# A deep-interaction recommender tower: the paced gathers wait for the lookup banks from the third gather on

## The edit

The third gather no longer waits for the five banks of high digits but for the first bank of lookups; the fourth to seventh wait for the second to fifth bank, and the eighth for nothing. Nothing else differs. `EAGER` is 2, `SMALL` 17, and `PICKS` has five entries.

```diff
                 for f in gathers(n):
 
-                    if f - SMALL == EAGER:
-                        pool.wait_ge(hi_full, HI_BANKS)
-                    if 0 < f - SMALL - EAGER <= len(PICKS):
-                        pool.wait_ge(pick_full, f - SMALL - EAGER)
+                    if 0 <= f - SMALL - EAGER < len(PICKS):
+                        pool.wait_ge(pick_full, f - SMALL - EAGER + 1)
                     nc.gpsimd.indirect_dma_start(raw[:, f, :], None, tables[f - SMALL],
                                                  bass.IndirectOffsetOnAxis(ids_sb[:, f:f + 1], 0)
                                                  ).then_inc(gathered[n], 16)
```

## The program it belongs to

```python
e = jnp.stack([tbl_0[ids[:, 0]], ..., tbl_38[ids[:, 38]]], axis=1)    # 1024 x 39 x 16
# in _L0_rec_ref(e, W0, W1):
x, outs = x_emb, []
for W in (W0, W1):
    inter = (x[:, :, None, :] * x_emb[:, None, :, :]).reshape(B, x.shape[1] * F, D)
    x = jnp.einsum('bid,hi->bhd', inter, W)
    outs.append(x.sum(axis=-1))
z = jnp.concatenate(outs, axis=-1)
h = jnp.concatenate([z, dense_ctx], axis=1)
h = jnp.maximum(h @ W_top1 + b_top1, 0.0)
h = jnp.maximum(h @ W_top2 + b_top2, 0.0)
y = h @ W_top3
```

## Where the time went without the edit

| | |
|---|---|
| time, median of 3 runs | 95.1 us (94.95 to 95.11) |
| profiled execution: its own time, its span | 95.78 us, 93.7 us |
| spans of the 8 cores in it | 91.3 to 93.7 us; cores 0 and 1 have 93.6 and 93.7 |
| busy: PE, DVE, POOL, ACT | 80%, 54%, 45%, 39% of the span |
| chain that ended last, largest shares | PE 43%, POOL 21%, DVE 17% |
| largest line of that chain | the gathers on POOL (line 287), 20% |

### Profiler output for the unedited kernel

The page is one execution under the profiler, slowest core; times in us unless marked ns, Lnnn a source line. Parts: engine busy times, 40 slices in busy tenths (PEclk is TensorE's granted clock), DMA queues, the critical chain, the costliest instruction groups (busy, mean ns, idle before and its releaser), DMA issues.

```text
span 93.7 us, 1178 instructions; the slowest of 8 cores (91.3 to 93.7 us)
## 1 busy us (share of the span) xinstructions
PE 75.0 (80%) x447; PEld 55.0 (59%) x447; DVE 50.7 (54%) x79; ACT 36.4 (39%) x71; POOL 41.9 (45%) x48
## 2 busy tenths in 40 slices
PE   4959900029109998999999999989999989999981
PEld 1258900028003346637888887656487869999970
DVE  5377997264001000547799599999975971000231
ACT  5108000431001012379584888988756361000220
POOL 0267745787778840035687879994200000000000
PEclk9999996555555699999999999999999999999999
DMA  1995497100011000067989700000000000000000
GB/s 39 145 209 196 65 277 302 33 7 4 7 7 14 7 7 0 0 144 263 381 266 328 276 26 3 7 0 0 0 0 0 0 0 7 0 0 0 0 0 0
DMA packets 1719, 7.08 MB, mean 76 GB/s; under 512 B 593, under 2 KB 1074, under 8 KB 1458
## 3 DMA queue, kind: packets, MB, share of 16 engines
q1 hardware_dynamic: 866, 6.76, 24.6%
q0 software_dynamic: 704, 0.18, 2.3%
q10 hardware_dynamic: 144, 0.07, 0.4%
HBM read 7.01 MB, written 0.00 MB: 75 GB/s over the span
## 4 chain that ended last, share of the span: by engine, by line
PE 43%; POOL 21%; DVE 17%; issue 8%; DMA 6%; ACT 2%; another core or an unknown queue 2%; DVEq 0%
POOL raw L287 20%; DVE sq_l L639 11%; PE x_ps L458 10%; PE sum_ps L343 4%; DMA ids_sb<-ids 3%; PE tr_ps L406 3%; PE x_ps L364 3%; DVE sq_h L636 3%; PE x_ps L361 3%; PE x_ps L300 3%; PE x_ps L362 2%; PE x_ps L388 2%; DMA raw<-table,ids_sb 2%; PE sum_ps L471 2%; PE tr_ps L380 2%
## 5 line engine op out<-in xcount | busy, mean ns | idle before, releaser
L287 POOL DMA_INDIRECT raw<-table,ids_sb x22 | 22.0, 999 | 11.5 <-issue 5.1
L294 POOL CAST sq_h<-sq 128x512 fp32r<-128x512 f32 x22 | 19.7, 917 | 12.5 <-ACT sq L500 12.1
L639 DVE TENSOR_TENSOR sq_l<-sq,sq_h 128x512 fp32r<-128x512 f32 x24 | 20.6, 908 | 2.0 <-POOL sq_h L294 1.8
L300 PE MATMUL x_ps<-zeros 128*128 128x512 bf16 x44 | 14.5, 479 | 5.6 <-DMA raw<-table,ids_sb 4.4
L500 ACT ACTIVATE sq<-sum_ps 128x512 f32<-128x512 f32 x28 | 16.3, 597 | 6.2 <-PE sum_ps L343 6.0
L300 PEld LDWEIGHTS x_ps<-zeros 128*128 128x128 bf16 x44 | 4.7, 117 | 12.4 <-DMA raw<-table,ids_sb 4.8
L343 PE MATMUL sum_ps<-et,pairs_sb 78*128 78x512 f32 x28 | 11.6, 421 | 0.0
L372 PE MATMUL x_ps<-w,w_in 128*39 128x128 f32 x14 | 3.2, 422 | 8.8 <-DVE w L658 8.8
L364 PE MATMUL x_ps<-sq_l,w0h 128*128 128x512 f32 x24 | 10.1, 421 | 0.1
L361 PE MATMUL x_ps<-sq_h,w0h 128*128 128x512 f32 x24 | 9.7, 403 | 0.0
L362 PE MATMUL x_ps<-sq_h,w0l 128*128 128x512 f32 x24 | 9.5, 395 | 0.0
(11 more groups left out here) (90 smaller groups left out, 101.2 us busy)
## 6 DMA issues: line engine op xcount, KB each, us to landing
top_in<-top_pack SPq DMA_DIRECT2D x1, 3844.0 KB, 15.4
w_in<-w_pack SPq DMA_DIRECT2D x1, 1500.5 KB
small_sb<-small_tables SPq DMA_DIRECT2D x1, 496.0 KB
small_sb<-small_tables SPq DMA_DIRECT2D x1, 480.0 KB
raw<-table,ids_sb POOLq DMA_INDIRECT x22
small_sb<-small_tables SPq DMA_DIRECT2D x1, 256.0 KB, 4.1
consts_sb<-consts ACTq DMA_DIRECT2D x1, 72.5 KB, 3.0
ids_sb<-ids SPq DMA_DIRECT2D x1, 19.5 KB, 3.2
```

Source lines behind the costliest of these rows:

```text
L287: nc.gpsimd.indirect_dma_start(raw[:, f, :], None, tables[f - SMALL], bass.IndirectOffsetOnAxis(ids_sb[:, f:f + 1], 0)).then_inc(gathered[ ...
L294: nc.gpsimd.tensor_copy(sq_h[u % RING][:, :], sq[u % RING][:, :]).then_inc(high_pool, 1)
L300: nc.tensor.matmul(x1_ps[2][:, :], zeros[:, 0:P], zeros[:, :], start=True, stop=True)
L639: nc.vector.tensor_tensor(sq_l[u % RING][:, :], sq[u % RING][:, :], sq_h[u % RING][:, :].bitcast(F32), ALU.subtract).then_inc(low_ready, 1)
```

## Forecast, written ahead of the run

The prediction took the kernel to be bound by GpSimd's gathers where the change acts: 95.1 us plus one slot of 1.2 us made 96.3 us, shaded to 96.2 us, with a range of 95.4 to 96.6 us.

## Measured

Run time went up by 1.1%.

| | before | after |
|---|---|---|
| time, median (range) | 95.10 us (94.95 to 95.21) | 96.23 us (95.82 to 96.38) |
| ratio after to before, 95% interval | | 1.0113 (1.0078 to 1.0147) |
| profiled execution: its own time, span | 95.78 us, 93.7 us | 95.82 us, 93.7 us |
| spans of the 8 cores in it | 91.3 to 93.7 us | 92.3 to 93.7 us |

The kernel became slower by 1.13 us, yet the two profiled executions have the same span on their slowest core. The profiled execution of before is above its kernel's median, and its two slowest cores are those that held the wait for an unknown queue. So the pair has to be read core by core, and gather by gather.

A forecast was written before the change was run, and what follows sets the result against it.

The forecast's parts named there:

- The sum: Whole kernel: 95.1 us plus one gather slot of 1.2 us on GpSimd gives 96.3 us.
- The path on core 1: GpSimd's gathers on the slowest core: seventh at about 14.92 us, released by the fifth bank, last at about 34.2.
- Each gather takes its successor's old place: GpSimd's paced gathers: third takes the fourth's place, seventh the eighth's; every later gather starts one slot, 1.22 us, later.
- The tower starts when the last gather has landed: End of core 1's gather chain: the tower waits for the last gather, which started at 32.99 us before.
- warm-ups: Work beside the gathers: warm-ups, like weights and lookups, have slack or hang on the gathers, so give no slot back.
- The strongest way to the other side: Before core 1's eighth gather: a 1.59 us unknown wait vanishes with one early gather less, giving 94.7 us; held unlikely.
- That the later banks matter, and not the third gather's own place: GpSimd's queue, follow-up forecast: the gather released by the second bank sets nearly all the cost, +0.9 to +1.2 us.
- The shading: GpSimd's slots stretched by VectorE's work on the weights may fall otherwise: 96.3 us lowered to 96.2 us.

## Review

### Why the prediction was right

**The main cause.** The change makes GpSimd's queue of 22 gathers about one slot later from the fifth gather on, and the tower (the products of fields and the MLP, which TensorE begins when the fields are gathered) hangs on that queue. The banks that release the gathers are the five PSUM banks in which TensorE looks up the small tables. On the mean of the 8 cores the fifth gather moved from 9.32 to 10.49 us, by 1.17 us, and a slot, from the start of one gather to the start of the next, is 1.21 to 1.25 us. From the start of the last gather to the end it takes 60.5 to 61.1 us with either kernel, on every core (60.75 us before and 60.59 after on the mean), so next to nothing behind it gave time back. Measured: 95.10 to 96.23 us, ratio 1.0113 (1.0078 to 1.0147).

**The sum** (95.1 us and one slot of 1.2 us) came out 1.13 us, with 0.74 to 1.40 us as the interval; its mechanism was right. Against the 14 later executions of before (median 95.24 us) it is 0.99 us. Three steps of its working did not come as drawn.

- *The path on core 1.* That core's seventh gather was to start at 14.92 us and its last at 34.2, since the profile of before had there a wait of 1.6 us for another core or an unknown queue, ahead of the eighth gather. After the change no core had this wait; core 1's seventh gather started at 12.61 us and its last at 32.13, and the slowest core was core 0, with its last at 33.05 us and the 93.7 us span of before. The profiled execution of before had that wait on two cores and was slower (95.78 us) than the median (95.1 us) to which the slot was added. On cores 2 to 7, which had no such wait, the eighth gather moved from 12.87 to 14.17 us on the mean, by 1.30 us, with a first gather that began 0.40 us later there (3.30 and 3.70).
- *Each gather takes its successor's old place.* Core 5's third and fourth gather were to start at 7.33 and 9.20 us and started at 8.20 and 9.49; 0.39 us of either is its later first gather. Nor is every gather held by its own bank: on cores 2 to 7 the sixth to eighth gather found their banks ready before the change (idle 0.27 to 0.30 us, as between any two gathers). The price is set by the first two banks alone.
- *The tower starts when the last gather has landed.* On cores 3, 4, 5 and 7 before the change it started later, behind 25 warm-up matmuls that TensorE runs when the sixteenth gather has landed (25.45 to 33.88 us on core 5). They hang on the same queue, as the prediction said of warm-ups, so the sum was not hurt.

**The strongest way to the other side** (the unknown wait ahead of the eighth gather goes away, 94.7 us) was half true. The wait was gone in the profiled execution after the change, and the time rose all the same. Its step that failed is to take 1.6 us off a median which that execution does not stand for: cores 0 and 1, which held the wait, had spans of 93.6 and 93.7 us in it, but medians of 92.5 and 91.6 us over 14 executions of before.

**That the later banks matter, and not the third gather's own place,** is one of two nearly equal paths. With the third gather left as it was and only the following ones put a bank later, the kernel took 96.33 us, ratio 1.0118 (1.0071 to 1.0166): the whole cost. With the third gather alone put behind the first bank, the fifth started at 10.47 us on the mean, again as late as in the change; its ratio of 1.015 (1.0036 to 1.0264) is too wide to say more. The fifth gather starts at the later of two times, two slots behind the first bank's release of the third, or one slot behind the second bank's release of the fourth, and here these two fall within about 0.3 us of each other (10.47 and 10.81 us where only one of them was moved). With the third gather freed of its wait the time was that of before, 0.9981 (0.9939 to 1.0023): the fourth and fifth stand for the same banks.

**The shading** by 0.1 us, for slots that VectorE's work on the weights stretches, had no ground in the result: from the eighth gather's start to the last's it is 18.2 us before and 18.3 after on the mean. That 96.2 us lies nearer to the measured time than 96.3 is luck. The stretched slots are there: while VectorE adds and subtracts weights on core 0 after the change, two gathers take 1.44 and 1.42 us in place of 0.94. They started 0.46 and 0.22 us after such an instruction of VectorE had, and ended 0.8 us after its end; a gather that had started 0.40 us before a shorter subtraction (28.05 and 28.45 us) took its 0.94. The Trainium skill, "SBUF — State Buffer", section "SBUF: two separate sides", says that GpSimd and VectorE share a pair of SBUF ports, which whichever starts first holds for its whole instruction, a VectorE instruction with two inputs in SBUF only against one of GpSimd that reads SBUF, and that descriptors for GpSimd's DMAs are made through it. The trace agrees, in that these instructions of VectorE have two inputs in SBUF, the gathers read their indices there, and of the gathers named here only those that started second were stretched, by 0.5 us each.

**What stays open.** Why the unknown wait comes and goes, no run here shows. It was not GpSimd's alone: before the change VectorE on core 1 also began with the fifth bank only at 14.69 us, beside the eighth gather's 14.92, though the matmuls of that bank had ended before 12 us by their records. When all pacing was taken away, VectorE stood in the same way for banks whose matmuls had ended; whether it is the same thing stays open.

### What to carry to other kernels

In a queue that runs without a gap to the point on which everything hangs, a wait moved to the next later event costs its shift in full behind the first element that has no idle time left, and two waits close behind each other do not add: look for the first element behind which no idle time is left, and ask what the latest of its releases is. Before a slot is added to a time, see whether the profiled execution stands for the median: here its slowest cores held a wait that others did not have. Count a pacing wait's price in the queue apart from what it protects; here one slot later cost 1.1 us, and no pacing at all 14.7.

### What the runs showed of the hardware

Taking every pacing wait from the gathers made cores 0 to 3 about 1.2 us faster and the whole kernel 14.7 us slower (109.92 against 95.24 us), since on cores 4 to 7 VectorE stood up to 13.0 us at a time (core 5) for banks of lookups whose matmuls had ended by their records, while GpSimd issued gathers back to back. Behind the first, which takes 1.09 to 1.13 us, a gather of 128 rows takes GpSimd 0.94 us and 0.27 to 0.31 us to the next; only gathers that met VectorE's work on the weights or on the gathered rows were longer, up to 1.86 us. The DMA of the last one landed 2.01 us after its start on the slowest core before the change and 2.36 us on that after it. The Trainium skill, "DMA: Bandwidth & Descriptors", section "Anatomy of one DMA — SWDGE (gpsimd) path", gives about 2.0 us as the fixed cost of a DMA on this path. The trace is near it.
